# Sums spread by a stream shuffle on VectorE, and two gated products moved from GpSimd to VectorE, in an eight-core attention and convolution block

## The edit

The matmul that spread the sums, its constant matrix and its PSUM bank are gone; VectorE's stream shuffle copies partition 16 of each group of 32 to all 32, from `OB` to `RS`, and ScalarE's Ln then works in place in `RS`. The middle part's two products, `hidden(2)` and `hidden(3)` on GpSimd, are done by VectorE at steps 116 and 117; those of the first part stay on GpSimd, and those of the last part were on VectorE already. The three filler matmuls are gone. Nearly all the tables of steps differ, and a few steps of the SyncE and GpSimd queues change places.

```diff
-FEED_AT = (-63, -56, -43, -29)
-RES_AT = (-79, -77, -68, -44)
-POOL_AT = (-32, -28, -21)
-SUMS_AT = (-20,)
-FILL_AT = (-24, -40, -30)
-A_AT = (-21, -19, -17, -16, -10, -9, -8, 2, 7, 9, 9, 11, 15, 18, 18, 19)
-D_AT = (10, 22, 27, 70)
-N_AT = (12, 22, 27, 75)
-Y_AT = (14, 26, 29, 83)
+FEED_AT = (-72, -66, -42, -30)
+RES_AT = (-85, -64, -61, -37)
+POOL_AT = (-25, -24, -24)
+SUMS_AT = (-31,)
+FILL_AT = ()
+A_AT = (-21, -21, -18, -14, -8, -8, -8, 3, 7, 9, 9, 11, 16, 18, 18, 20)
+D_AT = (10, 21, 27, 70)
+N_AT = (12, 23, 28, 83)
+Y_AT = (16, 26, 30, 86)
...
-PIN_AT = (28, 33, 85)
-M_AT = (30, 34, 36, 80, 80, 80, 83, 85, 88, 89, 94, 96)
-TAP_AT = (31, 32, 32, 34, 34, 49, 60, 61, 61, 63, 82, 82, 82, 89, 90, 101, 102, 104, 106, 106, 109, 109, 109, 109)
-GELU_AT = (81, 85, 86, 94, 115, 121)
-Z_AT = (104, 127, 133)
-L_AT = (127, 159, 167)
+PIN_AT = (29, 38, 89)
+H_AT = (116, 117)
+M_AT = (29, 32, 34, 73, 83, 85, 86, 90, 98, 101, 101, 101)
+TAP_AT = (34, 44, 46, 46, 46, 61, 71, 73, 76, 78, 89, 89, 92, 93, 94, 102, 104, 105, 112, 117, 123, 124, 125, 127)
+GELU_AT = (79, 94, 94, 96, 117, 120)
+Z_AT = (110, 128, 134)
+L_AT = (128, 147, 153)
...
             column_sums(0)
             add_window(2)
+            column_sums(1)
             second_outputs(0)
-            column_sums(1)
             add_window(3)
             second_outputs(1)
             column_sums(2)
+            hidden(0)
             second_outputs(2)
-            hidden(0)
+            hidden(1)
             second_outputs(3)
-            hidden(1)
-            hidden(2)
             second_outputs(4)
             second_outputs(5)
-            hidden(3)
...
-                    if kind == "sums":
-                        last = mm(bank(b0, C, 2 * QN[n]), cst[:, CSUM:CSUM + C], OB[n % 2][:, 0:2 * QN[n]], start=True, stop=True)
...
-                    if kind == "sums":
-
-                        if n >= 1:
-                            act.wait_ge(sem("w_y"), n)
-                        a(RS[:, 0:2 * QN[n]], bank(b0, C, 2 * QN[n]), ACT.Ln).then_inc(sem(f"bank_free{b0}"), 1)
-                        act.wait_ge(sem(f"bank_free{b0}"), freed)
-                        a(RS[:, 0:2 * QN[n]], RS[:, 0:2 * QN[n]], ACT.Exp, scale=-1.0).then_inc(sem("w_recip"), 1)
+                for n in step_of(D_AT, q):
+                    act.wait_ge(sem("w_sums"), n + 1)
+                    a(RS[:, 0:2 * QN[n]], RS[:, 0:2 * QN[n]], ACT.Ln).then_inc(sem("w_ln"), 1)
+                    act.wait_ge(sem("w_ln"), n + 1)
+                    a(RS[:, 0:2 * QN[n]], RS[:, 0:2 * QN[n]], ACT.Exp, scale=-1.0).then_inc(sem("w_recip"), 1)
...
-            def last_hidden():
-
-                h = len(PARTS) - 1
-                for grp in range(2):
-                    dve.wait_ge(sem("gelu"), 2 * h + grp + 1)
-                    dve.wait_ge(sem("x2_out"), 4 * h + 2 * grp + 2)
-                    ve.tensor_tensor(AC[h][grp][:], AC[h][grp][:], U[h][grp][:], ALU.mult).then_inc(sem(f"hidden{h}"), 1)
+            def hidden_product(h, grp):
+
+                dve.wait_ge(sem("gelu"), 2 * h + grp + 1)
+                dve.wait_ge(sem("x2_out"), 4 * h + 2 * grp + 2)
+                ve.tensor_tensor(AC[h][grp][:], AC[h][grp][:], U[h][grp][:], ALU.mult).then_inc(sem(f"hidden{h}"), 1)
...
+                for t in step_of(D_AT, q):
+                    dve.wait_ge(sem("w_out"), t + 1)
+                    if t >= 1:
+                        dve.wait_ge(sem("w_y"), t)
+                    ve.stream_shuffle(RS[:, 0:2 * QN[t]], OB[t % 2][:, 0:2 * QN[t]], [DH] * QUAD).then_inc(sem("w_sums"), 1)
...
+                for grp in step_of(H_AT, q):
+                    hidden_product(1, grp)
                 if q == L_AT[0]:
-                    last_hidden()
+                    for grp in range(2):
+                        hidden_product(len(PARTS) - 1, grp)
```

More of the change, by code:

```diff
@@ L94 @@
 SIDE_TAPS = [t for t in range(9) if t != 4]
-LEAD = 79
-FEED_AT = (-63, -56, -43, -29)
-RES_AT = (-79, -77, -68, -44)
-SECOND_AT = (-46, -38, -18, -13)
-BK_AT = (-28, -27, -20, -18)
-POOL_AT = (-32, -28, -21)
-SUMS_AT = (-20,)
-BLOCK_AT = (-18,)
-FQC_AT = (-19,)
-FILL_AT = (-24, -40, -30)
-PLACE_AT = (-36, -28, -17, -4)
-A_AT = (-21, -19, -17, -16, -10, -9, -8, 2, 7, 9, 9, 11, 15, 18, 18, 19)
-S_AT = (-11, 3, 13, 21)
-O_AT = (9, 16, 24, 31)
-D_AT = (10, 22, 27, 70)
-N_AT = (12, 22, 27, 75)
-Y_AT = (14, 26, 29, 83)
-C_AT = (3, 7, 10, 12)
-W_AT = (11, 12, 15, 16, 21, 23, 23)
-V_AT = (15, 24, 28, 28)
+LEAD = 85
+FEED_AT = (-72, -66, -42, -30)
+RES_AT = (-85, -64, -61, -37)
+SECOND_AT = (-57, -48, -24, -14)
+BK_AT = (-35, -18, -9, -7)
+POOL_AT = (-25, -24, -24)
+SUMS_AT = (-31,)
+BLOCK_AT = (-20,)
+FQC_AT = (-32,)
+FILL_AT = ()
+PLACE_AT = (-50, -26, -18, -3)
+A_AT = (-21, -21, -18, -14, -8, -8, -8, 3, 7, 9, 9, 11, 16, 18, 18, 20)
+S_AT = (-10, 5, 12, 22)
+O_AT = (9, 17, 25, 33)
+D_AT = (10, 21, 27, 70)
+N_AT = (12, 23, 28, 83)
+Y_AT = (16, 26, 30, 86)
+C_AT = (4, 7, 10, 12)
+W_AT = (11, 12, 15, 20, 20, 23, 23)
+V_AT = (16, 24, 24, 28)
 E_LAG = 1
 R_LAG = 2
[L122 to L132, removed]
-R_AT = (7, 13)
-GATES_AT = 1
-PIN_AT = (28, 33, 85)
-M_AT = (30, 34, 36, 80, 80, 80, 83, 85, 88, 89, 94, 96)
-TAP_AT = (31, 32, 32, 34, 34, 49, 60, 61, 61, 63, 82, 82, 82, 89, 90, 101, 102, 104, 106, 106, 109, 109, 109, 109)
-GELU_AT = (81, 85, 86, 94, 115, 121)
-Z_AT = (104, 127, 133)
-L_AT = (127, 159, 167)
-END = 170
+RANK_AT = (-20,)
+INDEX_AT = (-13,)
+CHOSEN_AT = (-7,)
+KEYS_AT = (-4,)
+FOLDQ_AT = (1,)
+FOLDB_AT = (-1,)
+FOLDV_AT = (6,)
+FOLDT_AT = (9,)
+VALUES_AT = (-9, -8, 10, -3)
+B_AT = (-5,)
+G_AT = (-11, -6, -2)
+R_AT = (7, 13)
+GATES_AT = 2
+PIN_AT = (29, 38, 89)
[5 more added lines that the diff above has]
+L_AT = (128, 147, 153)
+END = 156
 WNAMES = ("wq2", "wk2", "wv2", "wq0", "wq1", "wk0", "wk1", "wv0", "wv1", "pj0", "pj1")
@@ L164 @@
 POOLC = (0, 4 * DXB, 4 * DXB, 7 * DXB)
-CPOOL = CSUM + C
+CPOOL = CSUM
 NC32 = CPOOL + 11 * DXB
@@ L177, in shape_constants @@
     c[2, CSPLIT + 1] = -1
-    for m in range(128):
-        c[QUAD * (m // QUAD) + DH, CSUM + m] = 1
     row, col = np.arange(POOLK) // SIDE, np.arange(POOLK) % SIDE
@@ L358, in build @@
             jobs_at.setdefault(at0, []).append(("scores", n))
-        for kind, steps in (("block", BLOCK_AT), ("feed", FEED_AT), ("sums", D_AT), ("project", Y_AT), ("weights", W_AT), ("values", V_AT), ("maxima", A_AT), ("turn", S_AT), ("window_values", VALUES_AT),
+        for kind, steps in (("block", BLOCK_AT), ("feed", FEED_AT), ("project", Y_AT), ("weights", W_AT), ("values", V_AT), ("maxima", A_AT), ("turn", S_AT), ("window_values", VALUES_AT),
                             ("rank", RANK_AT), ("index", INDEX_AT), ("chosen", CHOSEN_AT), ("keys", KEYS_AT),
@@ L479, in _ @@
             sp.dma_start(W[:, WFIRST:WCOL["pin"]], wts[:, WFIRST:WCOL["pin"]]).then_inc(sem("w_loaded"), 16)
+            mask_rows(1)
             place(0, 0)
-            mask_rows(1)
             place(0, 2)
@@ L484, in _ @@
             place(1, 2)
+            taps()
             late_weights()
-            taps()
             place(2, 0)
@@ L645, in _ @@
             gates_ready()
+            third_part(2)
             start_output()
-            third_part(2)
             third_part(3)
@@ L797, in _ @@
                         pe.wait_ge(sem("w_split"), n + 1)
-                    if kind == "sums":
-                        pe.wait_ge(sem("w_out"), n + 1)
                     if kind == "project":
@@ L1077, in _ @@
                         functions("natural_log_exp_and_others")
-                    if kind in ("logits", "fold_q", "fold_v", "fold_t", "gates", "weights", "sums", "products", "window_values", "hidden"):
+                    if kind in ("logits", "fold_q", "fold_v", "fold_t", "gates", "weights", "products", "window_values", "hidden"):
                         act.wait_ge(sem("w_job"), order + 1)
```

## What the kernel has to compute

```python
x = x + depthwise3x3(x, pos_w) + pos_b          # (2, 128, 56, 56)
Q = feat = tokens(x)                            # 3136 tokens of 128 channels per image
blk = mean of each 8x8 block                    # 49 blocks
K_sel = blk[top_k(gelu(blk @ s1) @ s2, 4)]
y_cmp = mha(Q, blk, blk, weights[0])            # 8 heads of 16
y_sel = mha(Q, K_sel, K_sel, weights[1])
attn = softmax(q . k of the 7x7 window * scale) # per head
y_win = (attn @ v of the window) @ pj_w[2]      # weights[2]
g = softmax(layernorm(Q) @ g_w)
ym = g0 * y_cmp + g1 * y_sel + g2 * y_win + Q
t = depthwise3x3(ym @ pin_w, dw_w)              # 512 channels
x1, x2 = split(t)
out = layernorm(ym + (gelu(x1) * x2) @ pout_w)
```

## Baseline

| | before |
|---|---|
| median of 3 runs | 135.61 us (135.36 to 138.78) |
| the profiled execution | 134.69 us |
| its span, slowest core | 132.8 us (cores 130.1 to 132.8) |
| TensorE matmul, busy | 117.1 us, 88% |
| VectorE, busy | 83.5 us, 63% |
| ScalarE, busy | 64.4 us, 48% |
| GpSimd, busy | 56.3 us, 42% |
| granted TensorE clock, mean by core | 0.947 to 0.981 |

### One profiled run, no edit

The page is one execution under the profiler, slowest core; times in us unless marked ns, Lnnn a source line. Parts: engine busy times, 40 slices in busy tenths (PEclk is TensorE's granted clock), DMA queues, the critical chain, the costliest instruction groups (busy, mean ns, idle before and its releaser), DMA issues.

```text
span 132.8 us, 2790 instructions; the slowest of 8 cores (130.1 to 132.8 us)
## 1 busy us (share of the span) xinstructions
PE 117.1 (88%) x1007; PEld 84.4 (64%) x1007; DVE 83.5 (63%) x202; ACT 64.4 (48%) x144; POOL 56.3 (42%) x108
## 2 busy tenths in 40 slices
PE   6799279994999999999999999999999999798460
PEld 2256045993797773555567775687787899696240
DVE  0399963326697877769977846112699868791243
ACT  3531417339525253727178567855344425635460
POOL 8700004400003951999492391008031708999400
PEclk9999955999559999999999999999999999999999
DMA  3999984778999620023500000000000000000012
GB/s 88 204 271 241 225 212 116 206 201 178 255 268 174 153 67 0 16 68 91 132 0 5 4 6 0 2 5 0 0 2 5 0 0 0 7 0 0 0 43 78
DMA packets 11547, 11.03 MB, mean 83 GB/s; under 512 B 5582, under 2 KB 10446, under 8 KB 11406
## 3 DMA queue, kind: packets, MB, share of 16 engines
q1 hardware_dynamic: 9086, 9.20, 28.9%
q10 hardware_dynamic: 2448, 1.65, 5.2%
HBM read 6.28 MB, written 0.40 MB: 50 GB/s over the span
## 4 chain that ended last, share of the span: by engine, by line
PE 58%; DVE 16%; POOL 9%; issue 8%; DMA 3%; ACT 2%; POOLq 1%; SPq 1%; DVEq 0%
DVE FP L1178 7%; PE banks L957 6%; PE banks L857 5%; PE banks L717 5%; PE banks L921 5%; PE banks L940 4%; PE banks L884 4%; DMA XQ<-in_xq 3%; DVE wn L1336 3%; PE banks L903 3%; PE banks L821 3%; PE banks L918 3%; PE banks L691 2%; PE banks L914 2%; PE banks L911 2%
## 5 line engine op out<-in xcount | busy, mean ns | idle before, releaser
L1052 ACT ACTIVATE P<-banks 126x480 f32<-126x480 f32 (+5 forms) x32 | 14.4, 456 | 19.8 <-PE banks L940 19.8
L1304 DVE SCALAR_TENSOR_TENSOR AC<-banks,vec,AC 128x280 f32<-128x280 f32 (+5 forms) x48 | 19.1, 475 | 1.3 <-ACT AC L1034 1.3
L884 PE MATMUL banks<-D,WT 128*128 128x140 f32 (+1 forms) x144 | 18.3, 282 | 0.9 <-POOL D L605 0.8
L884 PEld LDWEIGHTS banks<-D,WT 128*128 128x128 f32 x144 | 17.4, 190 | 1.7 <-issue 1.3
L1336 DVE TENSOR_REDUCE wn<-banks 128x4 f32<-128x784 f32 (+2 forms) x16 | 13.7, 883 | 5.9 <-PE banks L903 5.9
L529 POOL TENSOR_TENSOR pk<-pr,pk 128x722 bf16<-128x722 f32 (+1 forms) x4 | 5.5, 1379 | 16.6 <-ACT pk L985 16.6
L539 POOL TENSOR_TENSOR YF<-YF,GW 128x232 f32<-128x232 f32 (+1 forms) x4 | 2.5, 631 | 23.0 <-DVE GW L1369 18.7
L957 PE MATMUL banks<-P,Vw 126*17 126x120 f32 (+5 forms) x256 | 10.8, 243 | 0.0
L940 PE MATMUL banks<-Q,K 128*128 128x120 bf16 (+5 forms) x128 | 10.2, 203 | 0.1
L940 PEld LDWEIGHTS banks<-Q,K 128*128 128x128 bf16 x128 | 7.4, 99 | 3.8 <-issue 1.1
L1110 ACT ACTIVATE mb<-banks 128x280 f32<-128x280 f32 (+1 forms) x12 | 4.7, 389 | 9.5 <-PE banks L884 5.6
(11 more groups left out here) (209 smaller groups left out, 251.6 us busy)
## 6 DMA issues: line engine op xcount, KB each, us to landing
K<-pk SPq DMA_DIRECT2D x12, 122.5 KB, 2.9
XF<-in_dwr SPq DMA_DIRECT2D x1, 1152.0 KB, 11.0
XF<-in_xf SPq DMA_DIRECT2D x2, 560.0 KB, 9.1
K<-in_cmask SPq DMA_DIRECT2D x3, 245.0 KB, 3.5
K<-pk ACTq DMA_DIRECT2D x6, 122.5 KB, 3.2
Q<-pk SPq DMA_DIRECT2D x12, 58.0 KB, 2.9
W<-in_wts SPq DMA_DIRECT2D x1, 544.0 KB, 10.9
W<-in_wts SPq DMA_DIRECT2D x1, 512.0 KB, 6.8
```

Of the source, the lines that this page charges most:

```text
L884: last = mm(dst, WT[:, dy, part, C * grp:C * (grp + 1)], D[h][:, part, :, dy:dy + OUT], start=(dy == 0), stop=(dy == 2))
L1052: a(P[q % 4][0:keys, 0:n], bank(SCORE_BANKS[q % 2], keys, n), ACT.Exp, scale=SCALE).then_inc(sem("w_exp"), 1)
L1304: ve.scalar_tensor_tensor(out=o, in0=src, scalar=v(V_DW + 9 * grp + SIDE_TAPS[k]), in1=o, op0=ALU.mult, op1=ALU.add).then_inc(done, 1)
```

## Forecast, written ahead of the run

The prediction took TensorE to bound the kernel from about 60 to 104 us, with the last stage belonging to GpSimd and VectorE. Its terms, 3.4 + 2 - 1.5 or about 3.9 us, gave 131.6 us, range 128.5 to 134.8 us.

## On the chip

The edit saved 2.6% of the run time.

| | before | after |
|---|---|---|
| median of 4 runs each | 135.49 us | 131.68 us (131.35 to 132.16) |
| ratio after / before | | 0.974, 95% interval 0.968 to 0.979 |
| profiled execution / its span | 134.69 / 132.8 us | 131.35 / 129.4 us |
| TensorE / VectorE busy | 117.1 / 83.5 us | 113.4 / 85.4 us |

The account below looks back on a forecast made before the run.

Parts of the forecast that it names:

- The spread of the sums leaves TensorE: Three spreads in TensorE's chain (0.78, 0.97, 0.97 us) and one opening the last stage (0.65 us) go: 3.4 us gained.
- The two products leave GpSimd: Last stage: last part's inputs ready about 0.8 us earlier, middle norm done before them; 1.5 to 2.5 us gained.
- VectorE pays: Four shuffles, at most 0.6 to 1.0 us each, and two products of about 0.8 us; 1 to 2 us charged.
- The new order may give or take 1.5 us: Whole kernel: the shifted order of everything else may move the gain of about 3.9 us by 1.5 us either way.
- The way to the other side: VectorE bounds the last stage, paying shuffle and products fully; TensorE idles at lower clock near the start; about 136.5 us.

## Looking back

### Why the prediction was right

The prediction was 131.6 us, and 131.68 us was measured. The main cause of the gain is the two named parts of the change together, not the new order of steps. With the shuffle and the two products put into the kernel before, its old steps kept, the ratio was 0.975 (0.968 to 0.982), against 0.974 (0.968 to 0.979) for the whole change; the new order (all tables of steps, the queue orders, no fillers) without the two parts gave 0.999 (0.995 to 1.003). Below, the window stage runs from the first window score to the last window product, the MLP stage from there to the last x2 matmul, and the tail from there to VectorE's last write; their lengths are medians over the eight cores of a profiled run.

- **The spread of the sums leaves TensorE.** The prediction took 3.4 us for it, all four matmuls at their full length. This is the step that missed most, by nearly half: the shuffle alone in the old order took 1.9 us off the time and 1.79 us off the window stage (52.14 to 50.35 us; 2.01 us on the cores that lose nothing at its head). The bands are the four strips of rows, each with one spread. Bands 1 and 2 gave 1.74 of their 1.94 us. Band 0's matmul had taken 0.78 us of TensorE's time and gave 0.27 us: a wait of 0.45 us took its place, for the bank that VectorE's subtraction `Sx` frees, as a reduction and that subtraction follow one another on VectorE there. In the new order band 0's shuffle gave nothing, and moving it ahead of the reduction brought 0.19 us. Band 3's 0.65 us became a 0.56 us wait for GpSimd's column sums. The chain of waits before had shown these matmuls in it, but not how close the next engine was behind.
- **The two products leave GpSimd.** The prediction read 1.5 to 2.5 us from the tail. In the old order the tail went from 10.83 to 9.37 us on every core, 1.46 us, by half of the mechanism that it gave: the middle part's norm no longer waits 1.2 us for GpSimd. The other half did not happen. The prediction had the middle norm out of the way before the last part's inputs are ready; but the last norm still queues behind it, 1.1 us after its last product is done (1.6 us before), and gained only by coming forward with it. In the new order the product stands on VectorE between the last taps, waits there for GpSimd and holds up the taps, and the tail gained 0.63 us. There the kernel with the products back on GpSimd took 1.4 us more all the same. Two of its eight cores fell to TensorE's lower clock at the end (a granted clock of 0.50) and lost 1.3 and 1.5 us, which is part of it at most, as a core at full clock ended only 0.4 us before the slowest; the remainder is not explained, nor clear of noise.
- **VectorE pays.** The prediction charged 1 to 2 us of the end for the shuffles and products. In the old order it was zero: the MLP stage stayed at 18.90 us with both, and where TensorE waits in it (0.56 and 0.85 us) it waits for GpSimd. The shuffles, priced at 0.6 to 1.0 us each, took 0.48 to 0.68 us. In the new order the shuffle cost that stage 0.2 us. The charge was 1.5 us too high, the gain from the spreads 1.5 us too high as well, and that from the products 0.5 us too high. That the sum, 3.9 us, came within 0.1 us of the 3.8 us measured is luck: wrong terms cancel.
- **The new order may give or take 1.5 us.** It did both. Beside the two parts, it lengthened the window stage by 1.15 us and the tail by 0.83 us, shortened the MLP stage by 0.36 us, and brought the latest start of the window scores on any core from 48.6 to 47.2 us. As the time is that of the slowest core, these cancel. That the latest start is due to the new order and not to chance in eight cores is likely. It was 47.2 to 48.1 us in the five profiled runs with the new order and 48.6 to 48.8 us in the three without. With the old one, the seven cores of these runs whose granted TensorE clock was 0.80 or lower on average from 15 to 40 us started the window scores at 47.6 to 48.8 us, and all other cores by 47.4 us; with the new one, eight cores with such a clock started at 46.0 to 47.6 us. What in the new order does so wasn't tried: the fillers' removal was never run by itself.
- **The way to the other side,** VectorE as the bound with TensorE idle at its lower clock near the start, didn't happen. From 15 to 40 us the granted clock was 0.73 on the slowest core before and after alike. VectorE did become busier in the last stage (13.21 of 15 us rather than 12.14 between 100 and 115 us), and TensorE waits for its taps there. The first such wait, 0.46 us, isn't there with the spreads back on TensorE, whose MLP stage is 0.2 us shorter. The second, 0.55 us, stands ahead of the middle norm, which starts 3.22 us after the end of the MLP stage rather than 2.50: that is most of the 0.83 us of the tail.

### What to carry to other kernels

Work taken off the bounding engine gives back only what lies between it and the next engine's chain at that place: look at each matmul's own neighbourhood for who would be waited for next, before adding up their lengths. Of four matmuls of one kind here, the first gave 0.27 of its 0.78 us, the two after it 1.74 of their 1.94 us, and the last, of 0.65 us, nothing.

A retuned order that comes with a change should be measured by itself; this one was worth nothing by itself, and beside the two parts it lengthened two of three stages. Compare stages over all cores, since single cores of one execution start up to 3 us apart; and leave out cores that lose time at the head of a stage, as 0.4 us lost there can hide what a change gave.

### What the hardware showed

An elementwise product of two SBUF tiles on VectorE takes about twice as long when it starts while one runs on GpSimd. In the kernel after, the product of 128x280 takes 0.81 us at 114.19 us, while GpSimd's product runs from 113.91 us for 0.77 us, and 0.45 us at 116.94 us. There it is GpSimd that starts second, at 116.98 us, and its operation of 128x112 takes 0.69 us rather than the 0.42 us of the next one. For the last part's products, 128x224, the kernel before and after show:

```profile
123.76 0.77 POOL L634 TENSOR_TENSOR AC<-AC,U 128x280 f32<-128x280 f32 x1
123.91 0.88 DVE L1312 TENSOR_TENSOR AC<-AC,U 128x224 f32<-128x224 f32 x1 [1.32 <-POOL U L627]
```

```profile
121.13 0.39 DVE L1301 TENSOR_TENSOR AC<-AC,U 128x224 f32<-128x224 f32 x1 [0.38 <-POOL U L626]
```

0.88 us beside GpSimd's product, 0.39 us without. So taking the middle part's product off GpSimd shortened VectorE's last product too, by 0.49 us. The end of the long one, 124.79 us, is 0.26 us behind that of GpSimd's: it reads as if VectorE had stood still for most of the time until GpSimd was done. This agrees with the Trainium skill, "SBUF — State Buffer", section "Who interferes with whom": a VectorE instruction with two SBUF inputs contends with a GpSimd instruction that reads SBUF, and the order of issue decides which of them blocks. The product of 290 columns after the last band's spread shows it too: 0.60 us before, beside GpSimd's operation on `D` at 105.24 us, and 0.45 us after, with nothing on GpSimd.

The stream shuffle took 0.68 us for 464 columns, and a tensor-tensor product of the same tile 0.63 us; its LOAD_MASK_SELECT took 0.014 us. The 174 columns between the two sizes of shuffle cost 0.20 us, or an estimate of 1.13 ns a column, which leaves 0.15 us that doesn't depend on the size. The Trainium skill, "VectorE: DVE Perf Modes", section "The perf-mode tier table (the rule you actually need)", has about 2400 ns for a shuffle of 2048 elements, with no faster mode for any type. That is an estimate of 1.17 ns a column, or 0.54 us for 464, and the trace agrees per column; the measured 0.68 us holds the other 0.15 us beside it.
